# A transformer block on eight cores: the first value groups, the split of x and the order of the opening rebuilt

**Profiler page.** One profiled execution on the slowest core, in us unless ns is written; L12 is line 12 of the kernel. 1 busy time (PEld: TensorE's weight loads), 2 busy tenths in 40 slices (PEclk: granted clock), 3 DMA queues, 4 the chain that ended last, 5 costly groups with the idle time before them and its releaser, 6 DMA issues.

```text
span 129.2 us, 2664 instructions; the slowest of 8 cores (128.3 to 129.2 us)
## 1 busy us (share of the span) xinstructions
PE 122.5 (95%) x923; PEld 116.1 (90%) x923; DVE 94.4 (73%) x315; ACT 87.4 (68%) x231; POOL 52.9 (41%) x87
## 2 busy tenths in 40 slices
PE   6999999999999999999999999999999999999940
PEld 6997899978899999999999989998999999999930
DVE  0665474756896989586887799898772698974892
ACT  3134566477697899889895876965968856666600
POOL 6326000160133647475647474525601373249201
PEclk9999999999999999999999999999999999999995
DMA  3999995290000000000000000000000000001001
GB/s 92 203 147 322 318 297 162 70 257 13 5 5 0 0 0 5 0 0 0 3 5 0 0 0 3 5 0 0 3 0 5 0 0 0 0 5 42 2 0 41
DMA packets 7661, 6.49 MB, mean 50 GB/s; under 512 B 576, under 2 KB 6752, under 8 KB 7648
## 3 DMA queue, kind: packets, MB, share of 16 engines
q1 hardware_dynamic: 7504, 6.26, 18.0%
q10 hardware_dynamic: 144, 0.07, 0.2%
HBM read 6.06 MB, written 0.26 MB: 49 GB/s over the span
## 4 chain that ended last, share of the span: by engine, by line
PE 76%; DMA 8%; issue 5%; DVE 3%; POOL 2%; SPq 1%; ACT 1%; POOLq 1%; DVEq 0%
PE bank L531 14%; PE bank L533 14%; PE bank L532 14%; DMA vp_mid<-in_w_qkv 8%; PE bank L793 7%; PE bank L630 7%; PE bank L599 6%; PE bank L841 4%; PE bank L822 3%; PE bank L646 2%; POOL late L473 2%; PE bank L587 1%; PE bank L609 1%; DVE work L1254 1%; PE bank L755 1%
## 5 line engine op out<-in xcount | busy, mean ns | idle before, releaser
L435 POOL TENSOR_SCALAR work<-work,row_inv 128x512 f32<-128x512 f32 (+3 forms) x32 | 16.9, 533 | 16.8 <-DVE row_inv L1262 16.8
L969 ACT ACTIVATE work<-work,neg_max 128x512 f32<-128x512 f32 (+3 forms) x32 | 17.7, 555 | 8.3 <-DVE neg_max L1254 8.3
L1043 ACT ACTIVATE vu<-bank,b 128x256 f32<-128x256 f32 x32 | 14.3, 475 | 4.3 <-PE bank L533 4.2
L793 PE MATMUL bank<-w,vu 128*128 128x128 f32 x116 | 16.5, 277 | 0.0
L1254 DVE CUSTOM_DVE_ANT_0 work<-bank,work 128x512 f32<-128x512 f32 (+3 forms) x32 | 14.9, 481 | 1.8 <-POOL work L426 1.5
L420 POOL TENSOR_TENSOR rstd<-var_eps,half_power 128x2 f32<-128x2 f32 x8 | 5.6, 701 | 22.6 <-DVE var_eps L1172 22.4
L793 PEld LDWEIGHTS bank<-w,vu 128*128 128x128 f32 x116 | 14.7, 191 | 0.2
L1427 DVE SCALAR_TENSOR_TENSOR late<-bank,qu_t,late 128x128 f32<-128x128 f32 x40 | 11.2, 343 | 2.7 <-PE bank L793 2.5
L1198 DVE TENSOR_TENSOR p_lo<-bank,p_hi 128x384 fp32r<-128x384 f32 (+2 forms) x26 | 12.2, 490 | 1.1 <-ACT p_hi L981 1.0
L630 PE MATMUL bank<-ident,work 128*128 128x128 f32 x80 | 11.7, 275 | 0.0
L981 ACT ACTIVATE p_hi<-bank 128x384 fp32r<-128x384 f32 (+2 forms) x26 | 10.8, 456 | 0.5 <-PE bank L630 0.3
(11 more groups left out here) (172 smaller groups left out, 373.7 us busy)
## 6 DMA issues: line engine op xcount, KB each, us to landing
w<-in_w_qkv SPq DMA_DIRECT2D x2, 512.0 KB, 12.6
late<-in_eW SPq DMA_DIRECT2D x1, 960.0 KB
w<-in_eW SPq DMA_DIRECT2D x1, 960.0 KB
work<-in_w_qkv SPq DMA_DIRECT2D x2, 256.0 KB, 5.3
work<-in_w_qkv SPq DMA_DIRECT2D x1, 512.0 KB, 9.7
vp_mid<-in_w_qkv SPq DMA_DIRECT2D x1, 512.0 KB, 10.6
vp_last<-in_w_qkv SPq DMA_DIRECT2D x1, 512.0 KB, 11.3
late<-in_w_out SPq DMA_DIRECT2D x1, 512.0 KB, 12.5
```

The source lines that it names most:

```text
L435: g.tensor_scalar(probs(u, c), probs(u, c), row_inv[:, c:c + 1], 1.0, ALU.mult, ALU.mult).then_inc(s["row_normed"], 1)
L793: last = mm(YE_BANK[k % len(YE_BANK)][:, tile(t)], hidden[:, e, tile(t)], w2[:, e, :], start=True, stop=True)
L969: a(probs(u, c), probs(u, c), ACT.Exp, bias=neg_max[:, c:c + 1], scale=-1.0, accum_out=row_sum[:, c:c + 1]).then_inc(s["row_exped"], 1)
L1043: a(hidden[:, e, 0:w], HID_BANK[k % len(HID_BANK)][:, 0:w], ACT.Relu, bias=b1[:, e:e + 1]).then_inc(s["hid_ready"], 1)
```

**Starting point.**

| what | number |
| --- | --- |
| time, median of 3 | 130.83 us |
| profiled execution, its own time | 130.91 us |
| span of its slowest core (core 2) | 129.2 us |
| spans of cores 0, 1, 3, 6 | 128.4, 128.7, 128.5, 128.3 us |
| TensorE busy, core 2 | 122.5 us, 95% of the span |
| VectorE, ScalarE, GpSimd busy, core 2 | 94.4, 87.4, 52.9 us |
| start of the first lookahead sum (line 599), cores 0, 1, 2, 3, 6 | 29.62, 29.88, 30.45, 29.69, 29.53 us |
| three fp32r steps of one value group, back to back, core 2 | 0.69 us (9.92 to 10.61) |
| granted TensorE clock, core 2, 0 to 41 us | 1.00 |

**Reference program.**

```python
# per core: x is [512, 128]; 8 heads of 128; blocks of 128 keys
x = x + layernorm(attention(layernorm(x)))
x = x + layernorm(moe(layernorm(x)))

def attention(x, w_qkv, w_out):
    qu, ku, vu, q, k, v = split(x @ w_qkv)           # each [8 heads, 512, 128]
    la = where(causal, 0, sigmoid(scale * qu @ ku.T))
    su = la (by key block) @ vu (by key block)       # lookahead sum
    scores = where(causal, scale * q @ k.T, -inf) - silu(su)
    return softmax(scores) @ v @ w_out

def moe(x):   # 15 routed experts, top 3 of a softmax, and one shared expert
    return shared_mlp(x) + sum_over_top3(prob * expert_mlp(x))
```

**Change tried.**

- Value groups 0 and 1 are single fp32 matmuls on the raw weights `w_raw["vu"]` and on `xn_t`, the whole turned x, instead of three fp32r matmuls each on the splits.
- ScalarE copies the turned x out of PSUM into `xn_t` itself (`turned_whole`); before, GpSimd added `xn_hi` and `xn_lo` for it.
- The split of the raw `vu` weights moves behind the split of x on ScalarE and VectorE. VectorE makes the whole of `wu_lo`; before, GpSimd made half of it.
- Seven value groups stand ahead of the weight transposes (before: four), spread over banks 0, 2, 3, 4, 1, 0, 7. Their order of steps is hi·hi, lo·hi, hi·lo.
- Group 7 stands ahead of the first weight product. No value group stands between the later transposes and products any more. The first projection of u comes ahead of the last two products, and value group 8 behind the lookahead logits.
- The dummy matmuls ahead of, between and behind the transposes of x go from 7, 3, 3 to 3, 2, 1.

The diff, cut to its core (the wait names `xt_whole`, `wu_lo_v`, `wu_lo_p` fall away in the list of semaphores, `xt_moved`, `wu_lo_made` are new):

```diff
         N_VALUES = 16
-        VALUE_BANK = [0, 2, 3, 0, 1, 0, 1, 0, 7, 0, 4, 5, 1, 7, 6, 0]
+        VALUE_BANK = [0, 2, 3, 4, 1, 0, 7, 0, 7, 0, 4, 5, 1, 7, 6, 0]
+        N_PLAIN = HALF_TILES
         VALUES_V = [1, 3, 5, 7] + list(range(8, 15))
...
-        def columns(half, part=None):
-            if part is None:
-                return slice(half * 512, half * 512 + 512)
-            return slice(half * 512 + part * 256, half * 512 + part * 256 + 256)
+        def columns(half):
+            return slice(half * 512, half * 512 + 512)
...
         N_CONSTS = 8
-        WARM_UP, KEEP_WARM = 9, (7, 3, 3)
+        WARM_UP, KEEP_WARM = 9, (3, 2, 1)
...
-            def value_weights_low(half):
-                c = columns(half, 1)
-                pool.wait_ge(s["wu_hi_made"], half + 1)
-                g.tensor_tensor(wu_lo[:, c], w_raw["vu"][:, c], wu_hi[:, c].bitcast(F32), ALU.subtract).then_inc(s["wu_lo_p"], 1)
             for lo, hi in HALVES:
                 inverse_root(lo, hi)
-            value_weights_low(0)
-            value_weights_low(1)
-            pool.wait_ge(s["xlo_made"], 2)
-            g.tensor_tensor(xn_t[:, :], xn_hi[:, :].bitcast(F32), xn_lo[:, :].bitcast(F32), ALU.add).then_inc(s["xt_whole"], 1)
...
                     wait_values(before[-1])
-                if k in (0, 2):
-                    pe.wait_ge(s["xlo_made"], k // 2 + 1)
-                if k in (0, 4):
-                    pe.wait_ge(s["wu_lo_v"], k // 4 + 1)
-                    pe.wait_ge(s["wu_lo_p"], k // 4 + 1)
                 if k == 8:
...
                     pe.wait_ge(s["b1_moved"], 1)
-                hi, lo = ((wu_hi, wu_lo), (wv_hi, wv_lo))[k // 8]
                 t, half = value_place(k)
                 c = columns(half)
-                mm3(value_bank(k)[:, :], xn_hi[:, tile(t)], xn_lo[:, tile(t)], hi[:, c], lo[:, c])\
-                    .then_inc(s["val_made"], 1)
+                if k < N_PLAIN:
+                    pe.wait_ge(s["xt_moved"], 1)
+                    pe.wait_ge(s["w_vu"], 16)
+                    mm(value_bank(k)[:, :], xn_t[:, tile(t)], w_raw["vu"][:, c], start=True, stop=True).then_inc(s["val_made"], 1)
+                elif k < 8:
+                    value_high(k)
+                    value_rest(k)
+                else:
+                    mm3(value_bank(k)[:, :], xn_hi[:, tile(t)], xn_lo[:, tile(t)], wv_hi[:, c], wv_lo[:, c])\
+                        .then_inc(s["val_made"], 1)
+            def value_high(k):
+                t, half = value_place(k)
+                c = columns(half)
+                pe.wait_ge(s["xhi_made"], len(HALVES))
+                if value_bank(k) is XT_BANK[0]:
+                    pe.wait_ge(s["xlo_made"], 1)
+                if value_bank(k) is XT_BANK[1]:
+                    pe.wait_ge(s["xt_moved"], 2)
+                pe.wait_ge(s["wu_hi_made"], half + 1)
+                mm(value_bank(k)[:, :], xn_hi[:, tile(t)], wu_hi[:, c], start=True, stop=False)
+                pe.wait_ge(s["xlo_made"], len(HALVES))
+                mm(value_bank(k)[:, :], xn_lo[:, tile(t)], wu_hi[:, c], start=False, stop=False)
+            def value_rest(k):
+                t, half = value_place(k)
+                pe.wait_ge(s["wu_lo_made"], half + 1)
+                mm(value_bank(k)[:, :], xn_hi[:, tile(t)], wu_lo[:, columns(half)], start=False, stop=True).then_inc(s["val_made"], 1)
...
                     pe.wait_ge(s["wt_moved_a" if k % 2 == 0 else "wt_moved_v"], (k - 4) // 2 + 1)
+                elif 4 + k in VALUE_BANK[:8]:
+                    wait_values(VALUE_BANK.index(4 + k))
                 for n in range(4):
...
                 value_group(k)
+            value_high(4)
+            wait_values(0)
+            value_high(5)
+            value_rest(4)
+            value_rest(5)
+            value_group(6)
             for k in range(4):
                 turn_weights(k)
-            value_group(4)
+            value_group(7)
             multiply_weights(0)
-            value_group(5)
             multiply_weights(1)
...
                 turn_weights(k)
-            value_group(6)
             multiply_weights(2)
             multiply_weights(3)
-            turn_weights(8)
-            turn_weights(9)
-            value_group(7)
+            for k in range(8, 10):
+                turn_weights(k)
+            pe.wait_ge(s["prod_lo"], 3)
+            project_u(0)
             multiply_weights(4)
             multiply_weights(5)
-            pe.wait_ge(s["prod_lo"], 3)
-            project_u(0)
-            wait_values(6)
+            wait_values(4)
...
             project_q(0)
-            value_group(8)
-            pe.wait_ge(s["xt_whole"], 1)
+            pe.wait_ge(s["xt_moved"], len(HALVES))
             lookahead_logits(0)
-            for k in range(9, 12):
+            for k in range(8, 12):
                 value_group(k)
...
-            value_weights_high(0)
+            def turned_whole(n):
+                t = tile(*HALVES[n])
+                act.wait_ge(s["xt_made"], n + 1)
+                if n:
+                    act.wait_ge(s["xlo_made"], n + 1)
+                a(xn_t[:, t], XT_BANK[n][:, t], ACT.Copy).then_inc(s["xt_moved"], 1)
+            turned_whole(0)
             turned_high(0)
             turned_high(1)
+            value_weights_high(0)
+            move_values(0)
+            turned_whole(1)
             value_weights_high(1)
-            move_values(0)
-            move_values(2)
+            for k in range(2, 8, 2):
+                move_values(k)
             move_weights(0)
             move_weights(2)
-            move_values(4)
             product_high(0)
...
             move_weights(6)
-            move_values(6)
             product_high(2)
...
             move_weights(8)
+            move_u(0)
             product_high(4)
             product_high(5)
-            move_u(0)
             q_high(0)
+            tanh_logits(0)
             move_values(8)
-            tanh_logits(0)
             for k in range(9, 12):
...
                 dve.wait_ge(s["wu_hi_made"], half + 1)
-                c = columns(half, 0)
-                low_part(wu_lo[:, c], w_raw["vu"][:, c], wu_hi[:, c]).then_inc(s["wu_lo_v"], 1)
-            value_weights_low(0)
+                c = columns(half)
+                low_part(wu_lo[:, c], w_raw["vu"][:, c], wu_hi[:, c]).then_inc(s["wu_lo_made"], 1)
             turned_low(0)
             turned_low(1)
+            value_weights_low(0)
+            move_values(1)
             value_weights_low(1)
-            move_values(1)
             move_values(3)
+            move_values(5)
             move_weights(1)
             move_weights(3)
+            move_values(7)
             product_low(0)
-            move_values(5)
             product_low(1)
...
             move_weights(9)
-            move_values(7)
             product_low(4)
```

More of the change, by code:

```diff
@@ L290, in castle_moe @@
         names = """zeros_made pads_made cw_padded x_loaded wo_loaded ffn_loaded rb_loaded consts_made stored
-            wt_made wt_moved_a wt_moved_v prod_made prod_hi prod_lo wu_hi_made wu_lo_v wu_lo_p w1_hi_made w1_lo_made
+            wt_made wt_moved_a wt_moved_v prod_made prod_hi prod_lo wu_hi_made wu_lo_made w1_hi_made w1_lo_made
             mid_made silu_zeroed b1_made b1_moved
-            xn_ready xt_made xhi_made xlo_made xt_whole val_made val_hi val_moved_a val_moved_v
+            xn_ready xt_made xhi_made xlo_made xt_moved val_made val_hi val_moved_a val_moved_v
             q_made u_made qhi_made qlo_made u_moved uhi_made quku_made tanh_la la_made su_made tanh_made silu_made silu_masked
```

**Forecast.** TensorE bounds the opening; the core starting its lookahead sum last sets the time. Core 2 gains 1.3 + 0.5 - 0.9, core 1 nothing (0.8 - 0.9): slowest core 129.2 to about 128.8 us, time 130.4 us (129.8 to 130.9, 8 of 10).

**Effect.** Run time went up by 11.1%.

The changed kernel takes 145.36 us (median of 4 runs, 145.12 to 145.44); before it was 130.83 us. The ratio is 1.111 (95% interval 1.1086 to 1.1134): 11% slower, where 130.4 us was forecast. One of the four runs of the kernel before beside it also took 145.57 us, and the ratio leaves it out.

The account below looks back on a forecast made before the run.

Parts of the forecast that it names:

- the first one: Behind the first lookahead sum, the remainder stays 98.75 us (core 2) and 98.8 us (core 1); the latest sum sets the time.
- the strongest slower case: New waits at third product and sum half as long again on late-x core: 131.1 us; slower by over 0.2%: 0.16.
- The early start: First value group on core 2 at about 7.8 us instead of 9.14, 1.3 us earlier; core 1 near 8.4, not 9.18.
- core 1 to become the slowest: Core 1 gains 0.8 less 0.9 us, nothing, and becomes slowest, its lookahead sum starting near 30.0 us.
- The added cost, some 0.9 us: Opening: plain groups 0.4 us, third product about 0.45, sum's operand about 0.3; fewer fp32/fp32r changes give back 0.15 to 0.2.
- The weight load: On core 2 the load ending at 13.4 us no longer holds the transposes, needed only near 14 us: 0.5 us gained.
- the forecast gain of 0.4 us: Whole kernel: slowest core from 129.2 to about 128.8 us, time 130.4 us; faster by over 0.2% with 0.60.

**Why the prediction was wrong.**

**The cause of the measured time.** From about 12 us on the changed kernel runs at a granted TensorE clock of 0.81 and not 1.00, and nearly all of its loss comes from that. TensorE is busy for 95% of the span in both kernels, and its busy time grew from 122.5 to 136.2 us. The stretch from the first lookahead sum to the end, whose code is the same, takes 111.6 us and not 98.8 us, which is 12.8 of the 14.2 us by which the slowest span grew (129.2 to 143.4). That is 1.13 times as long for a clock lower by a factor of 1.23; three matmul steps of one value group grew 1.14 times (0.69 to 0.79 us). What turned the fall of the clock from a rare event (3 of 42 runs of the kernel before) into the rule is two parts of the change together: the two plain fp32 value groups and the smaller number of dummy matmuls around the transposes of x. With the dummies put back (7, 3, 3) the kernel took 131.59 us and its clock fell in none of 10 runs; with the plain groups taken back and the dummies left few it took 131.12 us and fell in none of 10. With both kept and the order of the opening put back it took 146.57 us and fell in all of 5. Where both stood, 27 of 28 runs fell, the changed kernel's own four and both partial sets of dummies among them. These two parts alone, put into the kernel before with nothing else of the change, were not tried, so other parts may be needed beside them.

**The step that failed** is the first one: that the remainder behind the first lookahead sum is a constant 98.8 us, so that the time goes by the start of that sum. It measured 111.6 us. The 98.8 us was read from two cores of one kernel, both at clock 1.00, and it holds for as long as the clock does. In the kernel with dummies at 7, 2, 1, in one and the same execution, core 4 kept 1.00 and ended 98.9 us behind the start of its sum (128.5 less 29.57), while cores 0 to 3 fell to 0.81 and had spans of 143.1 to 144.2 us. The prediction treated the dummies as delay only, 0.21 us each, and a clock below 1.00 was no rival in it; the strongest slower case, new waits half as long again at 131.1 us, was another one.

**The early start.** The prediction had the first value group at 7.8 us on core 2, then the slowest, where it had been at 9.14 us. It started at 7.56 us there and at 7.81 us on core 6, the slowest of the changed kernel. It expected VectorE's second half of the normalised x to take 0.6 us without GpSimd's subtraction beside it: it took 0.60, against 0.99. It expected core 1 to become the slowest, as x comes late there; in this execution x came early on core 1 (first statistics at 3.70 us against 4.75) and the first value group started at 7.38 us, not 8.4. That an arrival belongs to a core was read from one execution and is not borne out.

**The added cost, some 0.9 us.** The prediction charged this for the plain groups and for the new waits at the third weight product and at the sum. The size was right, as the kernel with the dummies put back shows at clock 1.00. From the first value group to the lookahead sum it takes 21.64 us on core 2 (8.72 to 30.36) and 21.58 us on core 1; the kernel before took 20.70 us on core 1, where no weight load held it. The difference is 0.9 us. The parts: the two plain groups take 1.7 us, from 8.72 to 10.43 (the next group's second step starts at 10.66, and one step is 0.23), 0.85 us each as forecast, which is 0.32 us more than two groups from splits (0.69 us each), where the prediction rounded to 0.4; the third weight product starts at 20.32 us, 0.42 us behind the end of the transposes (forecast 0.45); the lookahead sum starts 0.28 us behind the last value group (forecast 0.3).

**The weight load.** The load of the second weight matrix was forecast to hold the transposes no longer, and it does not: the transposes of the second weight matrix start at 14.18 us in the changed kernel (core 6) and at 14.80 us in the one with the dummies put back (core 2), with no wait ahead of them, where the kernel before waited for the load until 13.42 us.

**What it would have been at clock 1.00.** The latest first value group of the changed kernel, 7.85 us, plus 21.6 us plus 98.8 us gives a span of 128.3 us, and with the 1.7 us between span and time before (130.91 less 129.2) about 130.0 us. This is an estimate; no run of the changed kernel had that clock. The kernel closest to it, with dummies at 7, 2, 1, kept the clock in one run of six and took 131.03 us, against 131.07 us of the kernel before beside it. So the forecast gain of 0.4 us is not shown even at clock 1.00.

**The clock itself.** In the profiled executions the clock of a core fell to 0.81 at most once, 3.8 to 5.1 us after the first plain group began, and stayed there while TensorE worked. When the plain groups were held back by 0.9 us on core 2, the fall came about 1.2 us later. The Trainium skill, "TensorE: Matmul & The Clock Gate", Part 1 (The HAM clock gate), tells of a peak-current limiter that takes a die to 13/16 of the clock, 1.95 GHz, once three of its cores run dense matmuls, and that operands of zeros do not trip. The level agrees with the 0.81 here. That three cores are enough and that a whole die falls does not: all eight cores of the kernel before ran at 1.00 up to the last slices with the TensorE of the slowest 95% busy, and cores fell in pairs, once cores 0 and 1 alone of eight. The part on zeros was not tested. That the cause is a current limit, and that a step from zeros or idleness to dense fp32 products trips it, is only argued: no run here shows a current.

**What stays open.** Why both parts are needed, and whether it is the number of dummies or the idle stretches that counts: adding four dummies ahead of x or four right ahead of the plain groups left 5 of 6 and 6 of 6 runs falling. The kernel with all dummies back ran on another chip than these two, and on their chip even the kernel before fell in 2 of 19 runs, so how safe the full set is there was not tried. An early start on splits alone, without plain groups, kept the clock in 7 of 11 runs only, and the kernel before, which has neither part, fell in 3 of 42. So the two parts raise the odds and are not the sole way into the fall. Why the kernel before falls at all is open too.

**What to carry to other kernels.**

Dummy matmuls ahead of the real work can be more than delay: before they are cut in a kernel on all eight cores whose TensorE is 95% busy, the granted clock of every core must be looked at over several runs, since here seven dummies of 0.21 us each decided 13.8 us (145.36 against 131.59). A remainder read from a trace holds at the clock of that trace only, and a forecast for such a kernel needs the other clock level as a rival with its own price. A kernel of which even a few runs sit 11 to 12% higher, as 3 of 42 did here, can be changed in its odds by a change of its opening alone. What counts is then the share of runs in which the clock falls, and one profile does not show it.

**What the runs showed of the hardware.**

The granted clock has a level of 0.81 beside 1.00 and the 0.5 of the last slice. It is taken up by neighbouring pairs of cores (0 and 1, 2 and 3, 4 and 5, 6 and 7), both cores of a pair in every run, but each pair for itself: in one execution cores 0 and 1 alone had it. In the changed kernel it lasted on core 2 from 11.8 us to past the end of TensorE's work at 138.1 us. It slowed the fp32r steps of 512 columns from 0.69 to 0.79 us for three, 1.14 times, and the whole kernel 1.11 times. On one core it came among dummy matmuls on zeros, with eight of them between value groups 3 and 4, and on another, in the order of before, just after an idle wait, 0.5 us and more behind the last product on real data. So what a core's own TensorE runs at that moment does not decide it. Two cores with the same instructions and starts 0.02 us apart (7.94 and 7.96 us) ended on either side, 128.5 and 143.6 us.
